# An AdaLN feed-forward kernel: gating moved ahead of the up projection's pace, products formed in place, down-weight turns moved to the product stage

## The diff under test

Gate halves are handed out to the up tiles by a table: up to three each, all 22 done by the tenth up tile, so that the range of the gated values is known before the eleventh ends. Their first tiles are loaded and quantised in the last up tile. In the product stage factors are quantised in place and the product overwrites the gate factor; eight tiles stay in SBUF and three are spilled. SP, no longer ACT, issues the spills. The w_down units wait unturned in their final place (`wdS`); PE turns them once the up projection has ended, and ACT copies one out after each product tile. The down projection takes 128 tokens at a time, in 32 chunks.

```diff
-SPILLED = 5
-DC, DT = 256, 2
+SPILLED = 3
+DC, DT = 128, 1
+        wdS = view(wd_region, 0, [MT, 8 * P], F16)
-        R_OFF = O_B
+        R_OFF = O_A + 32 * KB
...
-        UNIT_AFTER = {5: 0, 7: 1}
-        EARLY_UNIT_AFTER = {2: 0, 4: 1}
+        UNIT_AFTER = {6: 0}
+        EARLY_UNIT_AFTER = {3: 0}
+        GATES = ((0,), (1, 2), (3, 4), (5, 6, 7), (8, 9), (10, 11, 12), (13, 14), (15, 16, 17), (18, 19, 20), (21,), ())
+        TILE = (10, 9, 0, 1, 2, 3, 4, 5, 6, 7, 8)
+        GATE_HOME = (6, 0, 1, 3, 5, 2, 4, 7, 3, 5, 2)
+        UP_SLOT = {0: 1, 1: 0, 5: 1, 6: 0, 7: 1, 8: 0, 9: 1, 10: 0}
+        UP_HOME = {2: 2, 3: 4, 4: 7}
...
 SP, up projection
+            for m in range(MT):
+                for n in GATES[m]:
+                    if n + 2 < 2 * MT:
+                        load_gate(n + 2)
+                    if n < 2 * (MT - 1):
+                        store_gated(n)
+                if m < MT - 2:
+                    store_up(m)
+                if m == MT - 2:
+                    sp.wait_ge(s_gq, 2 * MT)
...
 SP, product stage
             for half in range(2):
+                load_product_up(2, half)
+            for k in (3, 4):
                 for half in range(2):
+                    load_product_gate(k, half)
+                    load_product_up(k, half)
+            AFTER_GATE = {2: 5, 3: 6, 4: 7, 5: 8, 6: 9, 7: 10}
+            AFTER_UP = {2: 5, 3: 6, 5: 7, 6: 8, 7: 9, 8: 10}
+            for j in range(2, MT - 2):
+                for half in range(2):
+                    sp.wait_ge(s_po, j * 2 + half + 1)
+                    i = j - FIRST_SPILLED
+                    if 0 <= i < SPILLED:
+                        sp.dma_start(od_v[:, i, half * HALF:(half + 1) * HALF], gate_at(j, half, kept))\
+                            .then_inc(s_pos[i][half], 16)
+                    if j in AFTER_UP:
+                        load_product_up(AFTER_UP[j], half)
+                    if j in AFTER_GATE:
+                        if j >= 5:
+                            sp.wait_ge(s_pos[j - 5][half], 16)
+                        load_product_gate(AFTER_GATE[j], half)
...
 DVE
-                prep(buffers, m + U1, 1, None, clear)
+                prep(buffers, m + U1, 1, None, clear, unturned=wdS[:, m])
...
+            for m in range(MT):
+                if m:
+                    up_range(m - 1, 1)
+                    for n in GATES[m][:max(1, len(GATES[m]) - 1)]:
+                        gated(n)
+                if m == MT - 2:
+                    dve.wait_ge(s_pr, 2 * MT)
...
+                    range_end(S, k=vm[:, 3:4], negated=((NINV, INV),))
+                    dve.sem_inc(s_par, 1)
+                up_range(m, 0)
+                if m == 0 or len(GATES[m]) > 1:
+                    gated(GATES[m][-1])
...
+            for k in range(MT):
                 for half in range(2):
+                    n = k * 2 + half
+                    dst = gate_at(k, half, kept)
+                    settle_wait(dve, (s_q2g, n + 1), (s_q2u, n + 1))
+                    V.tensor_tensor_reduce(dst, gate_at(k, half, kept_i), up_at(k, half, ups_i, kept_i), 1.0, st2[:, 1:2],
+                                           ALU.mult, ALU.max, st2[:, 1:2]).then_inc(s_po, 1)
+                    dve.wait_ge(s_po, n + 1)
+                    ch.then(V.tensor_reduce(st_lo[:, n:n + 1], dst, AX.X, ALU.min))
...
 ACT, up projection: where in an up tile's eight chunks the gate halves are quantised
+            QUANT_AT = {1: (1,), 2: (1, 5), 3: (0, 2, 5)}
+            SIGMOID_AT = {1: (3,), 2: (3, 7), 3: (1, 4, 7)}
...
 ACT, product stage
+            act.wait_ge(s_p0, 32)
             for half in range(2):
+                gate_factor(2, half)
             act.wait_ge(s_par, 4)
+            for k in range(MT):
                 for half in range(2):
+                    if k >= 2:
+                        act.wait_ge(s_pin[k % 3][half], loads_seen(k))
+                    up_factor(k, half)
+                    if k >= 3:
+                        gate_factor(k, half)
+                copy_weights(k + U1, 1, wdT8[:, k], 4 + k % 2)
...
 PE, after the up projection
+            for m in range(MT):
+                pe.wait_ge(hl_ready[1], U1 + m + 1)
+                pe.wait_ge(wt_copied[1], U1 + m)
+                for b in range(8):
+                    last = T.transpose(b16(4 + m % 2)[:, b * P:(b + 1) * P], wdS[:, m, b * P:(b + 1) * P], id16[:, :])
+                last.then_inc(hl_turned[1], 1)
```

More of the change, by code:

```diff
@@ L307, in build @@
         ni = at(O_WG, [2, HALF], I32)
-        R_OFF = O_B
+        R_OFF = O_A + 32 * KB
         R_END = R_OFF + (MT - SPILLED) * TOK * 4
         kept = at(R_OFF, [MT - SPILLED, TOK], F32)
[L312 to L318, removed]
-        o = O_A
+        kept_i = at(R_OFF, [MT - SPILLED, TOK], I32)
+        ups = at(O_A, [2, TOK], F32)
+        ups_i = at(O_A, [2, TOK], I32)
+        o = O_A
+        vd = at(o, [2, CH], I32)
+        o += 2 * CH * 4
+        hd = at(o, [2, 2 * CH], F16)
+        o += 2 * CH * 4
+        otmp = at(o, [2, DT * H], F32)
+        o += 2 * DT * H * 4
+        assert o <= R_OFF
+        o = R_END
         pd = at(o, [2, SPILLED * DC], F32)
         o += 2 * SPILLED * DC * 4
[L323 to L326, removed]
         ob = at(o, [2, DT * H], F32)
         o += 2 * DT * H * 4
[L329 to L333, removed]
+        x1b = at(o, [2, DT * H], F32)
+        o += 2 * DT * H * 4
+        assert o <= O_WU + WT
         cst = sb("cst", [P, C_END], F32)
@@ L434, in build @@
         s_p9 = sem("late_gate_product_loaded")
-        s_p5 = [sem(f"last_gate_product_loaded{i}") for i in range(2)]
-        s_pinb = [sem(f"first_product_inputs_loaded{i}") for i in range(2)]
-        s_pin = [sem(f"product_inputs_loaded{i}") for i in range(2)]
+        s_p0 = sem("first_gate_product_loaded")
+        s_pin = [[sem(f"product_inputs_loaded{i}_{j}") for j in range(2)] for i in range(3)]
         s_q2g = sem("product_gate_quantised")
@@ L440, in build @@
         s_po = sem("product_ready")
-        s_pos = [sem(f"product_stored{i}") for i in range(2)]
+        s_pos = [[sem(f"product_stored{i}_{j}") for j in range(2)] for i in range(SPILLED)]
         s_din = [sem(f"down_input_loaded{i}") for i in range(2)]
@@ L464, in build, with half_of, gate_at, up_at @@
         Z0_AFTER = {0: (1, 5), 1: (3, 6), 2: (3, 7)}
-        UNIT_AFTER = {5: 0, 7: 1}
-        EARLY_UNIT_AFTER = {2: 0, 4: 1}
-        def tile_of(k):
-            return MT - 1 - k if k < 2 else k - 2 if k < SPILLED + 2 else MT - 3 - (k - SPILLED - 2)
+        UNIT_AFTER = {6: 0}
[5 more added lines that the diff above has]
+        UP_HOME = {2: 2, 3: 4, 4: 7}
+        FIRST_SPILLED = 3
+        LAST_IN_HOME = {GATE_HOME[k]: k for k in range(MT)}
+        DOWN_TILES = [TILE[FIRST_SPILLED + i] for i in range(SPILLED)] + [TILE[LAST_IN_HOME[h]] for h in range(MT - SPILLED)]
+        def half_of(buf, i, half):
+            return buf[:, i, half * HALF:(half + 1) * HALF]
+        def gate_at(k, half, buf):
+            return half_of(buf, GATE_HOME[k], half)
+        def up_at(k, half, slots, homes):
+            return half_of(slots, UP_SLOT[k], half) if k in UP_SLOT else half_of(homes, UP_HOME[k], half)
+        def loads_seen(k):
+            return sum(16 if j == 2 else 32 for j in range(2, k + 1) if j % 3 == k % 3)
         def settle_wait(eng, *waits):
@@ L578, in _, with load_gate, store_gated, store_up @@
             load_units(MT - 2, prep_c[0])
[L580 to L589, removed]
-                sp.wait_ge(u_ev, (m + 1) * CHUNKS + 4)
[L591 to L598, removed]
+            def load_gate(n):
+                m, half = divmod(n, 2)
+                if n >= 2:
+                    sp.wait_ge(s_gq, n - 1)
+                sp.dma_start(graw[:, half], gd_v[:, m, half * HALF:(half + 1) * HALF]).then_inc(s_gin[half], 16)
+            def store_gated(n):
+                m, half = divmod(n, 2)
+                settle_wait(sp, (s_pr, n + 1))
+                sp.dma_start(sd_v[:, m, half * HALF:(half + 1) * HALF], nv[:, half]).then_inc(s_pst[half], 16)
+            def store_up(m):
+                sp.wait_ge(u_ev, (m + 1) * CHUNKS + 4)
+                sp.dma_start(ud_v[:, m], ubuf[:, 1 - m % 2]).then_inc(u_st[m % 2], 16)
             sp.wait_ge(g_st[2], 16 * N_SLOT[2])
@@ L604, in _ @@
                 sp.sem_inc(s_pst[s], 16)
-            for half in range(2):
-                sp.dma_start(graw[:, half], gd_v[:, 0, half * HALF:(half + 1) * HALF]).then_inc(s_gin[half], 16)
+            load_gate(0)
+            load_gate(1)
             load_units(MT - 1, prep_c[0], LAST)
[L608 to L619, removed]
+            for m in range(MT):
[9 more added lines that the diff above has]
+                    for half in range(2):
+                        sp.wait_ge(s_pst[half], 16 + 16 * (MT - 1))
+                        sp.dma_start(gate_at(1, half, kept), sd_v[:, TILE[1], half * HALF:(half + 1) * HALF])\
```

(173 more changed lines are left out.)

82 lines of the change are left out of this document (12 added, 70 removed).

## What the kernel has to compute

```python
def act_qdq(x, bits=16):                 # one range over the whole tensor
    mn, mx = min(x.min(), 0), max(x.max(), 0)
    scale = max((mx - mn) / qmax, 1e-12)
    zp = clip(round(-mn / scale), 0, qmax)
    return (clip(round(x / scale) + zp, 0, qmax) - zp) * scale
wg, wu, wd = (block_qdq_weight(w) for w in (w_gate, w_up, w_down))
xq = act_qdq(x)
up = act_qdq(xq @ wu.T)
gate = act_qdq(xq @ wg.T)
sig = fixed_qdq(sigmoid(gate), 1 / 65536)
gate = act_qdq(gate * sig)
o = act_qdq(gate * up)
out = residual + o @ wd.T
```

## The kernel as it stood

| | |
|---|---|
| time, median of 3 runs | 1093.32 us (1092.3 to 1093.76) |
| the profiled execution, its time / its span | 1094.56 us / 1092.7 us |
| busy PE / DVE / ACT | 884.3 / 760.6 / 467.9 us |
| up projection | 460.36 to 701.06 us |
| product stage, first product to last minimum | 721.47 to 847.85 us |
| down projection, first matmul to last | 857.61 to 1087.98 us |
| DMA in slices 28 and 29 of 40 (product stage) | 99% busy, 428 GB/s |
| granted TensorE clock, product stage / most of the rest | 0.5 / 1.0 |

### One profiled run, no edit

How to read it: one execution, slowest core, us unless ns; L and a number is a source line. 1 busy time by engine, 2 the same in 40 slices (tenths; PEclk the granted TensorE clock), 3 DMA queues, 4 the chain that set the end, 5 groups by cost and what they waited for, 6 DMA issues and landing times.

```text
span 1092.7 us, 14200 instructions
## 1 busy us (share of the span) xinstructions
PE 884.3 (81%) x5467; PEld 484.7 (44%) x5467; DVE 760.6 (70%) x953; ACT 467.9 (43%) x435; POOL 67.1 (6%) x75
## 2 busy tenths in 40 slices
PE   7869898789999999997999999600000699999998
PEld 7659777734444444443444444300000244444443
DVE  4585999877877877779877878887778444444342
ACT  1113224264233333355566566676655433333330
POOL 2513612000000000000000000000000000000000
PEclk9969999989999999999999999955555799999999
DMA  9695696203323322348588788579996233443331
GB/s 342 258 281 184 191 288 216 47 1 145 135 97 144 134 97 106 140 148 318 225 318 315 277 314 319 231 281 379 428 428 267 70 125 125 125 125 125 110 115 38
DMA packets 64681, 218.79 MB, mean 200 GB/s; under 512 B 4800, under 2 KB 20544, under 8 KB 50560
## 3 DMA queue, kind: packets, MB, share of 16 engines
q1 hardware_dynamic: 63200, 207.77, 52.7%
q10 hardware_dynamic: 1440, 10.49, 2.3%
HBM read 119.54 MB, written 98.70 MB: 200 GB/s over the span
## 4 chain that ended last, share of the span: by engine, by line
PE 68%; issue 15%; DVE 13%; ACT 2%; DMA 2%; SPq 0%; POOL 0%; DVEq 0%; POOLq 0%; ACTq 0%
PE bank L1588 31%; PE bank L1648 14%; PE bank L1653 7%; PE bank L1514 5%; PE bank L1601 3%; PE bank L1435 3%; DVE sb_arena L1021 2%; PE bank L1605 1%; DVE sb_st_lo L980 1%; PE bank L1485 1%; PE bank L1470 1%; DVE sb_arena L1019 1%; DVE sb_arena L857 1%; DMA sb_arena<-in_x_turned 1%; DMA gated_raw<-sb_arena 1%
## 5 line engine op out<-in xcount | busy, mean ns | idle before, releaser
L1588 PE MATMUL bank<-sb_arena 128*128 128x512 f16 x1920 | 420.6, 381 | 0.4 <-ACT sb_arena L1232 0.4
L1588 PEld LDWEIGHTS bank<-sb_arena 128*128 (+1 forms) x1920 | 187.6, 98 | 223.8 <-issue 3.3
L1648 PE MATMUL bank<-sb_wd_region,sb_arena 128*128 128x512 f16 x704 | 159.4, 383 | 155.7 <-ACT sb_arena L1370 155.7
L1648 PEld LDWEIGHTS bank<-sb_wd_region,sb_arena 128*128 128x128 f16 x704 | 69.4, 99 | 240.4 <-issue 158.8
L1232 ACT ACTIVATE sb_arena<-bank,sb_gS 128x512 f32<-128x512 f32 x88 | 60.5, 687 | 150.0 <-PE bank L1588 129.8
L979 DVE TENSOR_REDUCE sb_st_hi<-sb_arena 128x1 f32<-128x2048 f32 x43 | 98.0, 2279 | 3.3 <-ACT sb_arena L1232 3.1
L1100 DVE TENSOR_TENSOR sb_arena<-bank,sb_rowv 128x512 f32<-128x512 f32 x32 | 22.1, 691 | 111.4 <-PE bank L1653 111.4
L980 DVE TENSOR_REDUCE sb_st_lo<-sb_arena 128x1 f32<-128x2048 f32 x43 | 97.8, 2276 | 0.0
L1514 PE MATMUL bank<-sb_wd_region,sb_arena 128*128 128x128 f16 x1536 | 94.2, 223 | 0.0
L1514 PEld LDWEIGHTS bank<-sb_wd_region,sb_arena 128*128 128x128 f16 x1536 | 91.8, 100 | 4.2 <-issue 0.6
L1250 ACT ACTIVATE sb_arena<-bank,sb_uS 128x512 f32<-128x512 f32 x88 | 59.7, 686 | 69.0 <-PE bank L1588 68.0
(11 more groups left out here) (174 smaller groups left out, 887.4 us busy)
## 6 DMA issues: line engine op xcount, KB each, us to landing
gate_raw<-sb_arena SPq DMA_DIRECT2D x11, 2048.0 KB, 6.3
sb_arena<-gate_raw SPq DMA_DIRECT2D x22, 1024.0 KB, 8.7
gated_raw<-sb_arena SPq DMA_DIRECT2D x20, 1024.0 KB, 4.3
sb_arena<-gated_raw SPq DMA_DIRECT2D x20, 1024.0 KB, 13.0
up_raw<-sb_arena SPq DMA_DIRECT2D x9, 2048.0 KB, 9.3
sb_arena<-up_raw SPq DMA_DIRECT2D x18, 1024.0 KB, 15.8
product_raw<-sb_arena ACTq DMA_DIRECT2D x10, 1024.0 KB, 8.9
sb_arena<-product_raw SPq DMA_DIRECT2D x16, 640.0 KB, 6.0
```

The costliest lines, as they stand in the source:

```text
L1588: last = T.matmul(dst, lhs, rhs_of(xh * KT + k), start=(n == 0), stop=(n == 3 * KT - 1))
L1648: T.matmul(dst, hd[:, s, m * DC + t * P:m * DC + (t + 1) * P], wdT[:, m, wh], start=(m == 0 and wh == 0), stop=False)
```

## A guess before measuring

PE paces the projections and waits between them from 701 to 857 us, where DVE becomes the product stage's limit; 12 + 13 + 5 + 2 + 3 - 4 = 31 us saved gives 1062 us, range 1053 to 1074.

## On the chip

Run time went down by 2.4%.

The changed kernel takes 1067.31 us (median of 4 runs, 1065.27 to 1070.33) where the kernel before takes 1093.54 us (median of 4 runs, 1092.3 to 1094.95): a ratio of 0.9762, 95% interval 0.9736 to 0.9788. Of the first row, 1.5 us lie ahead of the gate projection, which starts at 266.15 us before and at 264.62 after, in work that the change leaves alone; the gate projection itself is 3.1 us shorter.

The account below looks back on a forecast made before the run.

Parts of the forecast that it names:

- The gap before the first product: From the last up matmul to the first product: 20.4 us would become an estimated 8.5 us, removing 12 us.
- The product stage: Between the projections: 126.4 us would become about 113 us, DVE the limit with some load waits, removing 13 us.
- The turns: In the projections: eleven turns of 0.45 us would leave, removing 5 us; ACT's eleven weight copies fit beside DVE.
- a unit that came late: In the projections: a late unit that stopped PE near 511 us would stop it less, removing 2 us.
- The crowded up tiles: In the up projection: four tiles taking three gate halves ask 405 GB/s of the DMA; 4 us allowed against the change.
- The way to end slower that was feared: Each crowded up tile stops PE about 9 us and lowers its clock, 11 us each: about 1102 us; slower 0.04.
- The down projection: Smaller chunks would start it about 2 us and end it about 1 us sooner, 3 us; PE's 1056 matmuls stay.

## Looking back

### Why the prediction was right, and what was mis-sized

The change made the kernel 26.2 us faster (1093.5 to 1067.3 us). The main cause is that less time passes with TensorE idle between the up and the down projection. The product stage fell from 126.4 to 113.65 us, because fewer bytes move and no product waits any more for the store of the one before. The gap from the last up matmul to the first product fell from 20.4 to 8.7 us, because VectorE's gating and the range of the gated values are done by then; of these 11.7 us about 6.7 are lost again to a new stall in the up projection. Turning w_down's units in the idle time gives 5 us more. The forecast was 1062 us in a range of 1053 to 1074, 31 us faster as the sum of its terms; the way and the range held.

- **The gap before the first product** was forecast to shrink by 12 us and shrank by 11.7. With the gating put back at its old pace the gap was 20.9 us and the kernel took 1072.1 us, so gating ahead, with what it costs elsewhere, is worth about 5 us.
- **The product stage** was forecast at 113 us, VectorE's 107.5 and some waiting for loads around the eighth tile, and took 113.65, with 6.2 us of VectorE's waits at that tile. What the forecast lacked is the cause of that waiting. It said that VectorE becomes the limit since 98 us of transfers fit beside its work; that was only half of it. With two more tiles stored, 4.2 MB, the stage grew to 123.1 us: the transfers still set its second half. With two tiles' loads issued as soon as their buffers were free, same bytes, it fell to 107.6 us and the kernel to 1059.5 us: the DMA had moved only 86 and 167 GB/s in two slices of 3.6 us, because these loads waited for products that they did not need, and was behind from there. A sum of bytes beside a sum of work gives only a bound; when each load may start decides how near the stage comes to it. In the kernel before, too, bytes were half the story: with 7.3 MB less to load its stage was 117.1 us instead of 126.4, and 9.5 us of waits for product stores remained. That the single product buffer held VectorE was not in the forecast.
- **The turns** of w_down's units, eight transposes each, were forecast to give 5 us by leaving the projections, and 2 us more for a unit that came late. With the turns back between the projections the kernel took 1072.3 us, 5.0 us more for both together; the wait for the late unit is 6.9 us with them and 4.8 us without. The eleven weight copies that ScalarE does in the product stage instead cost 0.35 us.
- **The crowded up tiles**, four that quantise three gate halves each, are the term that was mis-sized: 4 us were allowed against the change, about 6.7 came. In the one such tile before, ScalarE waited 6.4 us for a store and TensorE went on. In the changed kernel it went on through three such waits, of 5.8 to 6.4 us, and the fourth stopped it. That one comes in the second of two crowded tiles in a row; that this is why is not shown, and in the run with the early loads the first crowded tile stopped TensorE too, for 1.3 us. After the fourth wait TensorE stood for 3.8 us and then ran 5.4 us at a granted clock of 0.50, 1.2 GHz, so that 168 matmuls took 39.1 us, where 0.216 us each (804 in 173.7 us in the kernel before) makes 36.3. The way to end slower that was feared, four stops of about 9 us with a lowered clock after each, came as this one stop. With the gate loads cut to an eighth the stores landed in 4.1 us instead of 7.5, the stall was gone and the up projection took 237.3 us instead of 244.0: the DMA's load causes it. The Trainium skill, "TensorE: Matmul & The Clock Gate", Part 1, says that the half clock is the idle state, which activity lifts. The trace agrees, with 0.50 after the 3.8 us stall and 1.00 from 666 us on.
- **The down projection**, in chunks of half the size, starts 2.4 us sooner after the product stage and is 0.9 us shorter; 2 and 1 were forecast. No run changes the chunks alone.

By the two profiled executions the stages sum to 29.2 us where 31 were forecast, and 1.5 of the 29.2 lie ahead of the gate projection, in work that the change leaves alone. The medians differ by 3 us less than the two executions: the one profiled after was 2 us below its median, the one before 1 us above. The changed kernel's runs spread over 5.1 us, those with the gating at its old pace over 0.8 us, and those with short gate loads, which showed no stall, over 3.6 us. One part of the spread is the work ahead of the gate projection, which is the same in the changed kernel and its variants: in their profiled executions it ends between 264.2 and 266.7 us. What sets the rest stays open.

### What to carry to other kernels

Where stages wait for a range of a whole tensor, look for work that still runs on another engine after the bounding engine's last instruction, and finish it earlier; then ask the trace what that crowding does to the DMA, since an engine that absorbs three late stores may not absorb the fourth. In a stage of loads, products and stores, compare bytes and work, but then look for slices in which the DMA is idle before it is full: a load held back for a buffer that was long free costs as much as bytes do, 6 us here. Single buffers that are stored before they are written again show as waits of the producer for its own store.

### What the hardware showed that was not expected

A store of 1 MB took 4.1 us to land (the median) with the changed kernel's gate loads cut and 4.3 us in the kernel before, but 7.5 us in the changed kernel, where the DMA moved 356 GB/s from 600 to 661 us instead of 280 with the gate loads cut to an eighth. ScalarE waited for such a store, and TensorE for ScalarE. The stop of 3.8 us cost 6.6 us in all, since 2.8 us more went with the half clock after it.

The transfers between DRAM and SBUF held 425 to 429 GB/s from 750 to 810 us in the kernel before, with loads and stores in flight together, and 418 to 429 GB/s for 54 us in the changed kernel; 4.2 MB more took 9.4 us more. The Trainium skill, "DMA: Bandwidth & Descriptors", § Where 436 GB/s comes from, puts about 358 GB/s (a memory stack's 716, divided between two cores) as the binding limit of such transfers, beside a fabric ceiling of 435, and notes that its own 16 MB measurement of 425 is near the ceiling. Here, with one core at work, the measurement is near the ceiling too, and the measurement decides.
